# The column sum of the samples, moved from VectorE into TensorE's transposes

### What is the reference?

```python
out = v00 * (1 - wx_) * (1 - wy_) + v01 * wx_ * (1 - wy_) + v10 * (1 - wx_) * wy_ + v11 * wx_ * wy_
...
sampled = bilinear_sample(feature_map, sampling_points)
keys = jnp.einsum('bnpc,dc->bnpd', sampled, W_k)
values = jnp.einsum('bnpc,dc->bnpd', sampled, W_v)
```

### What does the change do?

The VectorE instruction that adds the two pixel columns, its buffers `g2` and its semaphore `g_summed` are gone. TensorE transposes each of the two columns straight from `G` and accumulates the two transposes in PSUM: two transposing matmuls a point where there was one. The first half of a tile waits for the first half of the weighting and for ScalarE's scaling, the second half for the second. GpSimd may overwrite a tile of `G` once it has been transposed, where it waited for the sums before.

```diff
-                        pool.wait_ge(g_summed, SUM_SHARES * ((b - 1) * TILES + t + 1))
+                        pool.wait_ge(t_full, 2 * ((b - 1) * TILES + t + 1))
...
-            def turn_samples(n, t):
+            def turn_samples(n, b, t):
 
+                if SCALED[t]:
+                    pe.wait_ge(g_scaled, b * sum(k > 0 for k in SCALED) + sum(k > 0 for k in SCALED[:t + 1]))
                 for half in range(2):
-                    pe.wait_ge(g_summed, SUM_SHARES * n + half + 1)
+                    pe.wait_ge(g_weighted, SHARES * n + half + 1)
                     if due(2 * (n - 1) + half + 1):
                         pe.wait_ge(t_moved, 2 * (n - 1) + half + 1)
                     for j in range(4):
-                        mm = nc.tensor.transpose(tbank[:, half, j, :], g2[t % 2][:, 4 * half + j, :], ident[:])
+                        for x in range(2):
+                            at = (2 * (4 * half + j) + x) * 2 * CH
+                            mm = nc.tensor.matmul(tbank[:, half, j, :], G[:, t, at:at + 2 * CH], ident[:],
+                                                  is_transpose=True, start=(x == 0), stop=(x == 1))
                     mm.then_inc(t_full, 1)
...
-            def sum_samples(n, b, t, share):
-
-                dve.wait_ge(g_weighted, SHARES * n + share + 1)
...
-                view = G[:, t, :].rearrange("p (k x c) -> p k x c", x=2, c=2 * CH)[:, half]
-                V.tensor_tensor(g2[t % 2][:, half], view[:, :, 0, :], view[:, :, 1, :], ALU.add).then_inc(g_summed, 1)
...
                     attend(n)
                     chains = chains + last
-                    add_up(n, t, 0)
                     fill(chains)
                     attend_sum(n)
-                    add_up(n, t, 1)
                     fill(chains)
```

More of the change, by code:

```diff
@@ L119 @@
 SHARES = 2
-SUM_SHARES = 2
 NORM_STEPS = 26
@@ L196, in build @@
         G = sb("G", [P, TILES, POINTS * 4 * CH])
-        g2 = [sb(f"g2_{k}", [P, POINTS, 2 * CH]) for k in range(2)]
         sT = [sb(f"sT{k}", [P, POINTS, P]) for k in range(2)]
@@ L270, in build @@
         g_scaled = sem("g_scaled")
-        g_summed = sem("g_summed")
         t_full = sem("t_full")
@@ L707, in start @@
                 offset_out(0)
-                turn_samples(0, 0)
+                turn_samples(0, 0, 0)
                 project(0, 0)
-                turn_samples(1, 1)
+                turn_samples(1, 0, 1)
                 pe.wait_ge(consts_in, 16 * len(CONSTS))
@@ L719, in body @@
                         after(b, t, nxt)
-                    if nxt or t < TILES - 2:
-                        turn_samples(TILES * b + t + 2, (t + 2) % TILES)
+                    if t < TILES - 2:
+                        turn_samples(TILES * b + t + 2, b, t + 2)
+                    elif nxt:
+                        turn_samples(TILES * b + t + 2, b + 1, t + 2 - TILES)
                     if t in TURN_FIRST:
@@ L1407, in start @@
                         weight_samples(t, 0, 0, t, share)
-                    for share in range(SUM_SHARES):
-                        sum_samples(t, 0, t, share)
                 dve.wait_ge(consts_in, 16 * len(CONSTS))
@@ L1419, in weigh @@
                         weight_samples(n + 2, b + 1, 1 - par, t + 2 - TILES, share)
[L1421 to L1425, removed]
                 for t in range(TILES):
```

### What did one profiled run look like?

One profiled execution on the slowest core, in us unless ns is written; L12 is line 12 of the kernel. 1 busy time (PEld: TensorE's weight loads), 2 busy tenths in 40 slices (PEclk: granted clock), 3 DMA queues, 4 the chain that ended last, 5 costly groups with the idle time before them and its releaser, 6 DMA issues.

```text
span 1681.3 us, 29174 instructions
## 1 busy us (share of the span) xinstructions
PE 1366.6 (81%) x8672; PEld 1090.2 (65%) x8672; DVE 1362.5 (81%) x4066; ACT 720.5 (43%) x1937; POOL 1103.2 (66%) x1036
## 2 busy tenths in 40 slices
PE   2345677988889888989889888988888888989897
PEld 1345575767667676767667666767667576867564
DVE  3487888989898988989797988989898898988422
ACT  0212335354544536354544535453544535453532
POOL 2777777776767677776757677676767677672000
PEclk9967788999999999999899999999999999999999
DMA  4333433343333334243333334233333333231000
GB/s 126 106 113 95 124 93 125 93 109 107 94 114 99 117 94 127 79 119 100 101 103 100 109 95 130 75 103 112 101 103 98 118 92 108 80 104 39 5 6 9
DMA packets 75337, 160.70 MB, mean 96 GB/s; under 512 B 38689, under 2 KB 40225, under 8 KB 72993
## 3 DMA queue, kind: packets, MB, share of 16 engines
q0 software_dynamic: 49152, 134.28, 27.4%
q1 hardware_dynamic: 26016, 24.39, 4.7%
HBM read 154.09 MB, written 4.51 MB: 94 GB/s over the span
## 4 chain that ended last, share of the span: by engine, by line
POOL 32%; PE 22%; issue 21%; DVE 18%; ACT 4%; DMA 3%; DVEq 1%; SPq 0%; POOLq 0%; ACTq 0%
POOL G L415 32%; PE pA L441 4%; PE ring L577 3%; PE kv L473 3%; DMA G<-in_fm_rows,idx 3%; PE ring L598 3%; PE ring L586 2%; DVE g L1114 2%; PE ring L573 2%; DVE av L1144 2%; DVE G L1101 2%; DVE states L1215 1%; ACT G L767 1%; DVE prodk L1119 1%; DVE prodv L1137 1%
## 5 line engine op out<-in xcount | busy, mean ns | idle before, releaser
L415 POOL DMA_INDIRECT G<-in_fm_rows,idx x1024 | 1095.9, 1070 | 422.9 <-issue 307.3
L473 PE MATMUL kv<-wkv,sT 128*128 128x128 f32 x2048 | 289.8, 300 | 130.6 <-DVE prodv L1137 121.0
L473 PEld LDWEIGHTS kv<-wkv,sT 128*128 128x128 f32 x2048 | 267.5, 211 | 168.2 <-DVE prodv L1137 157.0
L1101 DVE TENSOR_TENSOR G<-G,w 128x1024 f32<-128x1024 f32 (+1 forms) x256 | 269.7, 1054 | 41.6 <-DMA G<-in_fm_rows,idx 41.5
L767 ACT ACTIVATE G<-G,w 128x64 f32<-128x64 f32 x640 | 161.2, 334 | 238.8 <-DMA G<-in_fm_rows,idx 238.7
L821 ACT ACTIVATE a<-ring,b 128x384 f32<-128x384 f32 x288 | 165.4, 579 | 180.4 <-PE ring L577 106.2
L573 PE MATMUL ring<-X,w 128*128 128x384 f32 x288 | 127.1, 547 | 81.0 <-ACT a L821 29.9
L1114 DVE TENSOR_TENSOR g<-G 128x512 f32<-128x512 f32 x256 | 174.6, 683 | 0.6 <-ACT G L767 0.6
L758 ACT ACTIVATE sT<-tbank 128x512 f32<-128x512 f32 x256 | 137.1, 585 | 77.6 <-PE tbank L462 77.3
L462 PE MATMUL tbank<-ident,g 128*128 128x128 f32 x1024 | 143.9, 283 | 28.3 <-DVE g L1114 28.3
L462 PEld LDWEIGHTS tbank<-ident,g 128*128 128x128 f32 x1024 | 123.6, 148 | 46.7 <-DVE g L1114 32.6
(11 more groups left out here) (134 smaller groups left out, 2102.3 us busy)
## 6 DMA issues: line engine op xcount, KB each, us to landing
qc<-in_qcorn SPq DMA_DIRECT2D x16, 1024.0 KB, 5.7
G<-in_fm_rows,idx POOLq DMA_INDIRECT x1024
out<-fin SPq DMA_DIRECT2D x32, 96.0 KB, 2.3
corner_w<-in_wtab SPq DMA_DIRECT2D x1, 1024.0 KB, 6.9
out<-fin SPq DMA_DIRECT2D x16, 64.0 KB
w<-in_w_in SPq DMA_DIRECT2D x2, 192.0 KB, 2.6
H<-in_txt SPq DMA_DIRECT2D x16, 19.2 KB
out<-fin SPq DMA_DIRECT2D x16, 19.2 KB
```

The costliest lines, as they stand in the source:

```text
L415: nc.gpsimd.indirect_dma_start(out=G[:, t, k * 4 * CH:(k + 1) * 4 * CH], out_offset=None, in_=fm_rows, in_offset=bass.IndirectOffsetOnAxis ...
L473: mm = nc.tensor.matmul(kv[:, k, :], sT[t % 2][:, k, :], wkv[:], start=True, stop=True)
L1101: V.tensor_tensor(view, view, w4[par][:, t, at:to].unsqueeze(2).to_broadcast([P, to - at, CH]), ALU.mult).then_inc(g_weighted, 1)
```

### How fast was the old version?

| | us |
|---|---|
| time, median of 3 runs | 1683.78 (1680.67 to 1683.87) |
| the profiled execution's own time | 1683.14 |
| its span in the profile | 1681.3 |
| TensorE matmuls busy | 1366.6 (81%) |
| VectorE busy | 1362.5 (81%) |
| GpSimd busy | 1103.2 (66%) |
| ScalarE busy | 720.5 (43%) |
| the two-column sum on VectorE, 256 instructions | 174.6 |
| the transposes of the samples on TensorE, 1024 instructions | 143.9 |

### What was expected?

The prediction took VectorE and TensorE to set the pace in turns, no single engine bounding. It summed -1.4 us a batch to -18 us over some 13 full batches, plus some 4 us from the first: 1662 us, range 1630 to 1705 us.

### Faster or slower?

The changed kernel takes 1609.38 us (median of 4 runs, 1606.34 to 1612.41) where the kernel before takes 1683.82 us in the same comparison.

The account below looks back on a forecast made before the run.

Parts of the forecast that it names:

- VectorE and TensorE pace each other, and neither bounds alone: Where the change acts, both work nearly all the time and take turns setting the pace, about 11.9 us a tile.
- The relief is worth 1.36 us in the two windows where VectorE alone is full and 0.3 us in three others, 3.6 us a batch: Per batch of eight tiles, two VectorE-full windows give -2.7 us; three where TensorE waits for VectorE give -0.9 us.
- The added transposes cost 2.2 us a batch: Three TensorE-full windows take 3 x 1.04 = 3.1 us; their 1.8 us idle absorbs perhaps half, leaving +2.2 us.
- the three windows that the prediction charged: The windows of a batch in which TensorE is full, charged 1.04 us each for eight added transposes.
- A longer turn of the transposes can fill the wait for the key and value bank: TensorE waited most, 28.3 us in 800 us, for the product freeing that bank; a longer turn fills some.
- The sum, -1.4 us a batch: Terms of -2.7, +2.2 and -0.9 us for a batch of eight tiles; -18 us over some 13 full batches.
- The first batches give some 4 us: In the first batches, where VectorE is busier than TensorE, the change saves some 4 us more.
- The way to the other side, TensorE as the one limit: TensorE rises from 10.4 to 11.4 of 11.9 us a tile, other waits stay; 0.3 us more a tile, 1720 us.
- The earlier start of the transposes: Transposes may start behind the weighting and no longer behind the later additions; TensorE hardly waited there.

### Why was the prediction wrong?

The main cause of the measured outcome is VectorE's relief from the two additions a tile. With them put back on VectorE, where nobody waits for them, the kernel took 1672.2 us, where the kernel after takes 1609.4 and the kernel before 1683.8 us (1678.7 on the chip of that run). With the relief but without the added transposes (the second column left out) it took 1603.1 us. Two steps of the prediction failed above all: it priced the added transposes at 2.2 us a batch, which cost next to nothing, and it priced the relief at 3.6 us, which gave 5.5 us. Behind the first, and perhaps behind the second, stands an engine that it had no term for, GpSimd with its gathers. The length of a batch is taken from the VectorE instruction that writes a batch's gather row numbers, from its fifth to its sixteenth run.

- **VectorE and TensorE pace each other, and neither bounds alone: right, but not the whole of it.** Per steady batch of 95.2 us each was busy for about 83 or 84 us (697 and 706 us of 800). TensorE's idle time was mostly a wait for VectorE: for the values' product that frees the key and value bank 28.3 us in 800 us, now 8.3 us; for the two kinds of VectorE instruction that free the experts' banks 17.6 and 12.8 us, now 6.2 and 5.9 us. But GpSimd was bound too: its gathers and the gaps of 0.3 us between them filled 743 of 800 us, it waited only for the row numbers that VectorE writes once a batch (58.2 us), ScalarE waited for gathered data for 96.2 us, and gathers are 27.3% of the chain of waits in that stretch.
- **The relief is worth 1.36 us in the two windows where VectorE alone is full and 0.3 us in three others, 3.6 us a batch: right in direction, too small.** With the relief and no added transposes a steady batch fell from 95.2 to 89.7 us, 5.5 us, and the gathers held it there. With seven of eight gathers in each tile, the same kernel ran at 85.1 us a batch (what seven gathers would do to the kernel before was not tried). How 1.36 us a tile became 5.5 us a batch is not shown. It may be that the windows can't be priced one by one, since time that VectorE gains in one slot can shorten a wait of TensorE in another. The gathers offer a second way: their mean fell from 1.076 to 1.032 us, which for 64 of them is 2.8 us a batch, and GpSimd's wait for the row numbers fell from 58.2 to 41.6 us in 800. No run separates the two, and none shows what made the gathers shorter.
- **The added transposes cost 2.2 us a batch: this is the step that failed most in the steady batches.** With and without the second column a steady batch takes 89.8 and 89.7 us: the cost is about 0.1 us as the kernel stands. The smaller reason is that eight transposes in a running stream add 0.87 us, not 1.04 us, which is 0.5 us over the three windows that the prediction charged. The larger is that the kernel without them isn't faster, since the gathers hold it: they and their gaps take 85.4 us of its batch of 89.7 us, and for 4 us GpSimd waits for row numbers. TensorE only fills time in which it would have waited. The price is real where nothing else stands in its way: with seven gathers the second column costs 89.4 - 85.1 = 4.3 us a batch, 56 us in all. In the kernel before, where VectorE stayed loaded, doubling the transposes cost 20 us.
- **A longer turn of the transposes can fill the wait for the key and value bank: right, but it buys no time.** With the transposes doubled and VectorE unrelieved that wait fell from 28.3 to 7.9 us, and the kernel got 20 us slower.
- **The sum, -1.4 us a batch where -5.4 us was measured,** follows from both. Taken with the gathers in place, the terms are -5.5 us for VectorE's relief, where the prediction had -3.6 us, and +0.1 us for the transposes, where it had +2.2 us. The two errors point the same way, and together they are the 4 us a batch that were missed.
- **The first batches give some 4 us: too small.** They give 16 us. VectorE was busier than TensorE in them, 79 against 54 us between 100 and 200 us. Here too fewer gathers help: an eighth less brings the fifth batch's row numbers forward by another 23 us.
- **The way to the other side, TensorE as the one limit: it came true without the loss.** TensorE is busy for 766 of 800 us, and with an eighth fewer gathers its steady batch hardly changed (89.8 to 89.4 us), so it sets the steady pace. But its other waits did not stay. Its idle time in 800 us was 103 us before, 66 us with the transposes doubled and the sums kept, 79 us with the relief and no added transposes, and 34 us with both. So a TensorE that is 96% busy still runs a shorter batch.
- **The clock, which the prediction left out,** is not the main cause. Its mean rose from 0.948 to 0.974, and from 500 to 1300 us from 0.97 to 1.00, its upper level of 2.4 GHz. With the transposes doubled but the sums left on VectorE it rose too, to 0.964, and the kernel got slower, 1698.6 us. With the relief and no added transposes it was 0.958, and the time was 1603.1 us. Whether it has a small part in the gain was not separated.
- **The earlier start of the transposes:** with VectorE relieved, holding them back until the old places of the sums took 1613.2 us, 0.9613 of the kernel before where the kernel after is 0.9561. So the new order gives about 0.5%.

### What carries over to other kernels?

Where engines with fixed programs wait for each other, don't stop at the two that look fullest. Here GpSimd was busy for 66% of the span and left out, yet its gathers with the gaps between them filled 93% of the steady time. List for each engine what it does in one whole period, gaps and waits too: 88 us of gathers and gaps, 83 us of TensorE and 84 us of VectorE in a batch of 95.2 us. Then ask for the next floor. Here the kernel was held at 89.7 us a batch after the relief, and work added to TensorE below that floor cost nothing that could be measured. With the floor lowered by seven gathers of eight, the same work cost 4.3 us a batch.

### What did the runs show of the hardware?

Transposes of 4-byte data accumulate in PSUM like products: the second of a pair adds to the first, and in a stream they come one every 0.11 us (0.87 us for eight). A gather of 128 rows of 1 KB takes GpSimd 0.95 us in the median and 0.3 us more before the next; single ones take up to 2.4 us, and the mean from 500 to 1300 us lies between 1.03 and 1.08 us in all these kernels. The transposes went with a high clock: doubling them in the kernel before raised the mean granted clock from 0.948 to 0.964. In a stretch of the kernel after that holds a turn of 16 transposes, the clock was at its upper level of 2.4 GHz all through, while TensorE never stood idle (window, its length, busy us by engine, clock):

```profile
838.00:854.00 16.00, 16.00 (x141) 15.45 (x140) 11.78 (x29) 6.85 (x23) 12.35 (x13) 1.00 0.37 107
```

The Trainium skill, in "TensorE: Matmul & The Clock Gate", section "Part 4: PE-mode transpose", says that a transpose does not count as activity of TensorE in the way that a product does, and that the full clock does not engage for it. These kernels mix both kinds, so they don't test transposes alone; but here more of them came with a higher clock, not a lower one.
